# Loads of the first context and the first tiles' rows reordered, and the last pair's division moved, in a fused attention and expert kernel

## What was changed

The load of the first batch's context is issued by ScalarE's queue, ahead of its two small loads, and no longer by the sync engine between x and Wq. The sync engine issues the rows of tiles 0 and 1 behind the first and second piece of slot 0's weights, reads the other slots' owners afterwards, and issues the rows of tiles 2 to 5 ahead of slot 1's weights. In the last pair, the conversions of slot 0's last two pieces move from places 5 and 6 to 6 and 7; tile 1's `x_hi` and `x_lo` stand ahead of the third piece, and the load of the gelu table behind the fourth. `out_norm` of the last pair stands ahead of the low half of the fourth piece instead of behind the first split of the hidden values.

```diff
@@ -449,7 +449,7 @@
     SCATTER_AT = 7
     GATE_TURN, LOGITS, GAP_EXP, RANKS, PLACE = (3, 4), 5, 6, 7, 7
     TAIL_BANK = 5
-    SLOT_0_AT = (1, 3, 5, 6)
+    SLOT_0_AT = (1, 3, 6, 7)
     STEP = {"logits": ((4, 3), (3, 6)), "top": ((5, 0), (4, 0)), "index": ((5, 1), (4, 1)), "gap": ((5, 3), (4, 2)),
             "gap_exp": ((5, 5), (4, 5)), "chosen": ((5, 5), (4, 4)), "both": ((5, 6), (4, 5)), "share": ((6, 1), (4, 6)),
             "mix": ((6, 3), (4, 7)), "rank": ((7, 4), (5, 4)), "rows": ((7, 6), (5, 5))}
@@ -525,7 +525,6 @@
         rows_v = T["rows"][0:E * REGION, :].rearrange("(e b t p) d -> b p e t d", e=E, b=B, p=P)
         acc_v = T["acc"][0:TT * P, :].rearrange("(b t p) d -> b p t d", b=B, p=P)
         sp.dma_start(x_of(0), x_v[0]).then_inc(x_loaded, 16)
-        sp.dma_start(ctx_in, ctx_v[0]).then_inc(ctx_loaded, 16)
         sp.dma_start(wq_in, A["L0_xattn_Wq"].rearrange("(k p) n -> p k n", p=P)).then_inc(wq_loaded, 16)
         sp.dma_start(wkv_in[:, :, 0:INNER], wkv_v[0]).then_inc(wk_loaded, 16)
         sp.dma_start(wkv_in[:, :, INNER:2 * INNER], wkv_v[1]).then_inc(wv_loaded, 16)
@@ -547,15 +546,20 @@
             if b > 0:
                 accumulator(b - 1)
         sp.wait_ge(X.first_table, 4)
-        owners = [X.expert_of(sp, slot) for slot in range(E)]
-        for i in range(PIECES):
+        owners = [X.expert_of(sp, 0)]
+        W.load(sp, 0, owners[0], 0)
+        sp.wait_ge(sorted_rows, LAST * 2 * NT * 16)
+        X.load(sp, 0)
+        W.load(sp, 0, owners[0], 1)
+        X.load(sp, 1)
+        for i in range(2, PIECES):
             W.load(sp, 0, owners[0], i)
+        owners += [X.expert_of(sp, slot) for slot in range(1, E)]
         sp.wait_ge(proj_ready, PAIRS * CHUNKS)
+        for t in range(2, X_RING):
+            X.load(sp, t)
         for i in range(PIECES):
             W.load(sp, 1, owners[1], i)
-        sp.wait_ge(sorted_rows, LAST * 2 * NT * 16)
-        for t in range(X_RING):
-            X.load(sp, t)
         sp.wait_ge(acc_set, LAST * 16)
         X.load_bias(sp)
         for i in range(PIECES):
@@ -680,6 +684,7 @@
                 pool.wait_ge(X.row_added, (t + 1) * 16)
 
     def on_scalar(act):
+        act.dma_start(ctx_in, A["ctx_1024"][0].rearrange("(t p) d -> p t d", p=P)).then_inc(ctx_loaded, 16)
         act.dma_start(vec_t[:, 0:VEC_W], A["vectors"]).then_inc(vec_in, 16)
         act.dma_start(alpha[:], A["L0_ffn_alpha"].partition_broadcast(P)).then_inc(alpha_in, 16)
         act.wait_ge(consts, 3)
@@ -759,8 +764,12 @@
                 gate_copy(b - 1, j - 3)
             if b > 0 and (m, j) == step("gap_exp", b):
                 gap_of(b - 1)
+            if pair == PAIRS - 1 and j == UNITS - 2:
+                X.x_hi(act, 1)
             if pair == PAIRS - 1 and j in SLOT_0_AT:
                 W.hi(act, 0, SLOT_0_AT.index(j))
+            if pair == PAIRS - 1 and j == UNITS - 1:
+                act.activation(X.warm_gelu[:], X.warm_gelu[:], ACT.Gelu_apprx_tanh)
 
         for t in range(NT):
             latent_norm(0, t)
@@ -803,9 +812,6 @@
                     side(b, m, j + 1)
                     if u + LEAD < UNITS_ALL:
                         hi(u + LEAD + 1)
-                    if u + LEAD == UNITS_ALL - 2:
-                        act.activation(X.warm_gelu[:], X.warm_gelu[:], ACT.Gelu_apprx_tanh)
-                        X.x_hi(act, 1)
                     if u == 2:
                         act.wait_ge(wo_loaded, 16)
                         act.activation(wo_hi[:], wo_in, ACT.Copy, scale=W_SCALE).then_inc(w_hi_done, 1)
@@ -1137,6 +1143,10 @@
                 output(b, 1, j - 2)
             if b > 0 and (m, j) == step("rank", b):
                 route_place(b - 1)
+            if pair == PAIRS - 1 and j == UNITS - 2:
+                X.x_lo(dve, 1)
+            if pair == PAIRS - 1 and j == UNITS - 1:
+                out_norm(pair)
             if pair == PAIRS - 1 and j in SLOT_0_AT:
                 W.lo(dve, 0, SLOT_0_AT.index(j))
 
@@ -1236,7 +1246,6 @@
                     if u + LEAD < UNITS_ALL:
                         lo(u + LEAD + 1)
                     if u == UNITS_ALL - 2:
-                        X.x_lo(dve, 1)
                         dve.wait_ge(acc_set, LAST * 16)
                     if u == 4:
                         dve.wait_ge(bo_hi_done, 1)
@@ -1254,7 +1263,6 @@
                         if b == LAST and m == 6:
                             first_tiles(i)
         X.split(dve, 0, 0)
-        out_norm(PAIRS - 1)
         for t in range(TILES):
             if t > 0:
                 X.y(dve, t - 1)
```

## What the kernel has to compute

```python
def xattn(latents, context):                       # latents = layernorm(x)
    lat, ctx = layernorm(latents, w, b), layernorm(context, w, b)
    q, (k, v) = lat @ Wq, split(ctx @ Wkv)         # 16 heads of 64
    attn = softmax(clip(q @ k.T * 64 ** -0.5, -11, 11))
    return (attn @ v) @ Wo + bo

def ffn(xf):                                       # xf = layernorm(x)
    top_vals, top_idx = top_k(xf @ Wg, 2)
    comb = combine(softmax(top_vals), top_idx) * alpha
    for e in range(8):
        a = gelu(layernorm_e(xf) @ fc1_w[e] + fc1_b[e])
        out += (a @ fc2_w[e] + fc2_b[e]) * comb[:, e:e + 1]
    return out

x = x + xattn(layernorm(x), ctx_1024)
x = x + ffn(layernorm(x))
```

## The kernel as it stood

| | |
|---|---|
| time, median of 3 runs | 1017.95 us (1016.04 to 1019.2) |
| the profiled execution | 1015.14 us, span 1013.4 us |
| TensorE, VectorE, ScalarE busy | 91%, 89%, 80% of the span |
| GpSimd busy | 16% |
| chain that ended last | VectorE 50%, TensorE 26%, ScalarE 10%, issue 7%, DMA 4% |
| mean granted TensorE clock | 0.992 |

### Its profile

How to read it: one execution, slowest core, us unless ns; L and a number is a source line. 1 busy time by engine, 2 the same in 40 slices (tenths; PEclk the granted TensorE clock), 3 DMA queues, 4 the chain that set the end, 5 groups by cost and what they waited for, 6 DMA issues and landing times.

```text
span 1013.4 us, 32781 instructions
## 1 busy us (share of the span) xinstructions
PE 924.7 (91%) x13118; PEld 653.1 (64%) x13118; DVE 903.0 (89%) x1666; ACT 807.7 (80%) x1279; POOL 164.5 (16%) x163
## 2 busy tenths in 40 slices
PE   3889999999899999989999999999768988999995
PEld 2456567677566766756676676667556756777773
DVE  6999999999999999999999999999979999666663
ACT  5888889888888898888889888978677877566662
POOL 3020000002200003230000402003004252223322
PEclk9999999999999999999999999999999999999998
DMA  8700000170000018000001500001384463322221
GB/s 276 200 2 2 2 3 2 40 198 23 3 1 2 2 50 231 23 1 2 2 2 51 168 24 2 2 2 45 126 306 114 122 192 89 48 46 50 46 43 22
DMA packets 51458, 64.96 MB, mean 64 GB/s; under 512 B 3392, under 2 KB 47312, under 8 KB 51184
## 3 DMA queue, kind: packets, MB, share of 16 engines
q1 hardware_dynamic: 43648, 53.07, 17.1%
q0 software_dynamic: 7232, 9.60, 5.5%
q10 hardware_dynamic: 432, 0.19, 0.1%
HBM read 33.80 MB, written 29.05 MB: 62 GB/s over the span
## 4 chain that ended last, share of the span: by engine, by line
DVE 50%; PE 26%; ACT 10%; issue 7%; DMA 4%; SPq 1%; POOL 1%; DVEq 0%; POOLq 0%; ACTq 0%
DVE space L911 18%; DVE space L906 8%; DVE w L846 7%; ACT space L734 4%; PE ps L306 4%; PE ps L1372 3%; PE ps L1330 3%; DMA out<-xf 3%; PE ps L1435 2%; PE ps L298 2%; ACT space L727 2%; PE ps L300 2%; PE ps L299 2%; PE ps L308 2%; DVE space L919 2%
## 5 line engine op out<-in xcount | busy, mean ns | idle before, releaser
L734 ACT ACTIVATE space<-space 128x1024 f16<-128x1024 f32 x256 | 267.8, 1055 | 77.5 <-DVE space L906 77.0
L911 DVE SCALAR_TENSOR_TENSOR space<-space 128x1024 f16<-128x1024 f16 x256 | 311.7, 1220 | 12.6 <-ACT space L734 11.8
L727 ACT ACTIVATE space<-ps 128x1024 f32<-128x1024 f32 x256 | 247.5, 1023 | 11.7 <-PE ps L1372 11.4
L1389 PE MATMUL ps<-w,space 128*128 128x65 f16 x2048 | 212.0, 194 | 29.7 <-DVE space L911 22.4
L1389 PEld LDWEIGHTS ps<-w,space 128*128 128x128 f16 x2048 | 187.9, 98 | 59.7 <-issue 30.7
L1391 PE MATMUL ps<-w,space 128*128 128x64 f16 x2048 | 211.7, 192 | 0.0
L1393 PE MATMUL ps<-spare,space 128*128 128x65 f16 x2048 | 211.5, 194 | 0.0
L1391 PEld LDWEIGHTS ps<-w,space 128*128 128x128 f16 x2048 | 187.0, 98 | 9.4 <-issue 0.3
L1372 PE MATMUL ps<-w 64*128 64x512 f16 x1536 | 188.6, 379 | 0.0
L1393 PEld LDWEIGHTS ps<-spare,space 128*128 128x128 f16 x2048 | 187.2, 97 | 0.0
L906 DVE TENSOR_SCALAR space<-space 128x1024 f32<-128x1024 f32 x256 | 166.2, 688 | 3.7 <-ACT space L727 2.8
(11 more groups left out here) (214 smaller groups left out, 1475.7 us busy)
## 6 DMA issues: line engine op xcount, KB each, us to landing
rows_by_expert<-blank SPq DMA_DIRECT2D x32, 530.0 KB, 11.5
w_even<-in_L_ffn_fc_w SPq DMA_DIRECT2D x12, 512.0 KB, 4.8
w_odd<-in_L_ffn_fc_w SPq DMA_DIRECT2D x12, 512.0 KB, 6.7
xf<-rows_by_expert SPq DMA_DIRECT2D x39, 132.5 KB
w_even<-in_ctx SPq DMA_DIRECT2D x4, 1024.0 KB, 6.2
space<-in_L_ffn_fc_w SPq DMA_DIRECT2D x8, 512.0 KB, 8.2
x<-in_x SPq DMA_DIRECT2D x4, 512.0 KB, 6.9
space<-in_L_xattn_Wkv SPq DMA_DIRECT2D x2, 1024.0 KB, 13.8
```

Source lines behind the costliest of these rows:

```text
L727: act.activation(expo[:, u % E_RING], ps[:, bank:bank + 2, :].rearrange("p a b -> p (a b)"), ACT.Exp, scale=DH ** -0.5, bias=math.log(LO_S ...
L734: act.activation(p_hi[:, u % P_RING], expo[:, u % E_RING], ACT.Copy, scale=1 / LO_SCALE).then_inc(hi_done, 1)
L911: dve.scalar_tensor_tensor(out=p_lo[:, u % P_RING], in0=p_hi[:, u % P_RING], scalar=-LO_SCALE, in1=expo[:, u % E_RING], op0=ALU.mult, op1= ...
L1389: pe.matmul(o_ps(h, n, OW), p_hi[:, slot, w], vals[:, parity, st, h, 0:OW], start=st == 0 and n == 0, stop=False, skip_group_check=True)
```

## Expected

The wait for the first expert tile's rows was taken to set the pace around 740 us. Savings of 2.4 + 0.85 + about 0.3, together 3.5 us, with the start neutral, gave 1014.5 us, range 1011.3 to 1017.5.

## Measured

The kernel needs nearly the same time, 0.27% less.

| | before | after |
|---|---|---|
| time, median of 20 runs each | 1018.23 us | 1015.07 us |
| ratio after to before | | 0.9973, 95% interval 0.9966 to 0.9981 |
| span of the profiled execution | 1013.4 us | 1014.2 us |
| context lands (chain of waits) | 9.74 us | 13.26 us |
| last pair's division ends (timeline) | 752.06 us | 750.87 us |

The change makes the kernel 2.75 us faster by the ratio (0.27% of 1018.23; 1.9 to 3.5 us by its interval); the two medians lie 3.16 us apart. The two profiled executions do not show it: the one of before is among the fastest of its kernel (1015.14 us, where the runs lie between 1014.36 and 1019.59). So the traces are read by stages here.

What follows compares the result with a forecast made beforehand.

Steps and rivals of the forecast that it cites:

- the gain at the transition: Change from attention to expert tiles, around 740 us: earlier rows, moved division and smaller effects together save 3.5 us.
- within 0.3%: Whole kernel: the outcome that its time stays within 0.3% of the time before, chance 0.39.
- faster: Whole kernel: the outcome that it becomes faster by more than the 0.3% band, chance 0.53.
- a wash: Kernel start: context load on ScalarE's queue, issued 0.5 us earlier but sharing engines; between 0.5 us gained and 1 lost.
- how the kernel might become slower: Start: context lands with Wq, about 12.9 instead of 9.7 us; later waits eat the transition's gain; about 1021 us; slower 0.08.
- The rows: First expert tile: rows issued about six microseconds earlier no longer land last, taking 2.42 us off ScalarE's order.
- The division: Last attention pair: its division with reciprocal, placed in VectorE's 2.25 us hole, costs the path nothing, saving another 0.85 us.
- 0.3 us for the rest: Transition: perhaps some tenths from the table load no longer being ahead of the second tile's conversion, about 0.3 us.

## Looking back

### Why the total was right though both of its halves were off

**Main cause.** The gain comes from the end of the attention stage, and the start gives more than half of it back. At that end TensorE and ScalarE had waited for the first expert tile's rows (3.31 and 2.42 us in the first profile), and TensorE had waited 4.03 us for the division of the last pair of heads. With the new order of loads, conversions and division there, and the start left alone, the kernel took 1011.25 us against 1017.04, ratio 0.9942 (0.9925 to 0.9958), 5.9 us. With only the context's load moved to ScalarE's queue it took 1021.23 us, ratio 1.0032 (1.0019 to 1.0045), 3.3 us slower. The product, 0.9974, is the whole change's 0.9973.

**The total.** The prediction was 1014.5 us, 3.5 us below the time before; measured were 1015.07 us and, by the ratio, 2.75 us. The total held by luck, because two misses ran against each other: the gain at the transition was taken too small (3.5 us against 5.9), and the start's loss for nothing (against 3.3). Of the chances given, 0.27% is the case "within 0.3%" (0.39), by a little, and not the likelier "faster" (0.53).

**The start: the step that failed.** The prediction put the context's own queue down as "a wash", between 0.5 us gained and 1 us lost. Only in the sentence on how the kernel might become slower did it say that the context could land with Wq, at about 12.9 us. It landed later still: in the two profiles where the context shares the engines with Wq and the weights behind it, at 13.26 and 13.49 us; in the five with the sync engine's queue alone, between 9.58 and 9.99 us. VectorE's statistics, norms and conversions start when it lands, and the first pair's division stood 3.75 us later with the start alone changed. Holding back Wq and the loads behind it until the context was there brought it in by 8.46 us on the very same queue, so the sharing is the cause. The trace had the evidence beforehand: in one queue, VectorE had x by 4.79 us, the context landed at 9.74 and Wq at 12.85 us, so the order of issue was what kept the urgent load ahead. The Trainium skill, in "DMA: Bandwidth & Descriptors", section "Queues, rings and completion order", says that each DMA engine takes turns between the queues that have work, a packet at a time. The traces agree: Wq landed 1.3 us earlier than before (11.5 against 12.85 us) and the context 3.5 us later. Why the context lost so much of the share was not tried. A possible reason is the size of the packets, the pieces in which a load is moved: with Wq held back, ScalarE's queue moved 1.11 MB in 1328 packets from 1 to 8.2 us (the context and two small loads), and the sync engine's queue 1.12 MB in 286 packets from 9.2 to 13 us (the weights). No run tested it.

**The rows: right in mechanism, and in size within the interval.** The wait for the first tile's rows was on the path, and loading them between the first weights alone made the kernel 2.6 us faster (ratio 0.9974, 0.9964 to 0.9985); the prediction had 2.42 us, ScalarE's idle time in one execution. In three other profiles with the late rows the same idle time was 3.07, 3.27 and 3.09 us, so that one execution had the shortest wait. The prediction issued the rows about six microseconds earlier; measured against the division of the last pair but one it was 8.8 us (1.13 us ahead of it instead of 7.68 behind).

**The division and the order of conversions: near in the traces, open by the times.** The prediction had 0.85 us for the division, placed in a hole of 2.25 us that VectorE had ahead of the last conversion of the first expert's weights, and 0.3 us for the rest. The stage from the division of the 31st of 32 pairs to the first tile's output took 39.52 us before, 36.78 with the rows alone, 36.47 with the conversions reordered as well, and 35.58 with the division moved too: steps of 2.74, 0.31 and 0.89 us, in sum 3.94. VectorE's nearly full order behind it passed this on: the last tile's output stood 3.91 us earlier. But the hole was another one. With the conversions reordered and the division left behind, the last two conversions ran back to back (2.36 us together), and 1.20 us of idle VectorE stood ahead of the first split of the hidden values; these were gone with the division ahead. By the times the division's move is worth 2.3 us (1011.25 against 1014.10, ratios 0.9942 and 0.9965), with intervals that overlap, so its size stays open.

**What was missing in the 3.5 us.** The times give 5.9 us, the first profile of before against the one with only the transition changed 3.94. The missing part lies in the choice of the profile: the first one's execution took 1015.14 us, 1.90 below its kernel's median of 1017.04, the other 1011.32, at its median. Four executions with the old transition took 39.5 to 41.4 us over that stage, mean 40.62, where the new one took 35.5 twice, so 5.1 us on the average. In two of those four the outputs from the twelfth tile on were late by another 1.1 us, with a granted clock of 0.86 and 0.79 from 842 to 850 us where the first profile had 1.00; that is about 0.55 us more on the average. Together that is about 5.6 us, inside the interval. The mean granted clock of whole executions points to a part of it. It was above 0.990 in 4 of 21 runs of the kernel before (median 1015.46 us) and in 4 of 6 with only the transition changed (1010.94); in the others, at 0.984 to 0.988, the medians were 1017.45 and 1013.05 us. Like against like that is 4.4 to 4.5 us, and the rest is that the higher clock came more often. Six runs do not tell whether the new order makes it so.

### What to carry to other kernels

In this kernel the load that the chain waits for was safer ahead of the competing loads in their own queue: a queue of its own also let those later loads compete, and for half a microsecond of earlier issue it landed 3.5 us later. Work that waits for the same thing as the path (a division behind the last values) belongs into a hole that the busy engine has, once it is known where that hole stands after the other moves; and loads for the next stage go out as soon as their addresses are known. Price a wait from several executions: here one profile had the shortest of four.

### What the runs showed that was not expected

- The small load of 52 KB behind the context on ScalarE's queue landed 13.5 us after its issue instead of 2.3 us. It was not needed sooner here.
- Executions of the same kernel differ in the pace of single stretches of TensorE. The same twelve projections near 26 us took 2.93 us in one execution and 4.21 in another, and the attention stage behind them stood later, by 1.09 us at the first pair's division and 0.75 us at the 31st's. The profile shows a granted clock of 1.00 from 24 to 30 us in both, so the cause stays open.
- After the wait for the rows the clock could fall: at 740 to 744 us, behind 3.90 us of idle TensorE, the run with Wq held back was granted 0.50 (1.2 GHz, the lower of the two levels); in the first profile of before, behind 3.31 us, it was 1.00 (2.4 GHz). With the early rows that stretch was at 1.00 in all three runs in which only the transition, or part of it, was changed.
